# Reordering SyncE's transfers and the router's update inside a one-core attention tower kernel

### What is the reference?

```python
h = embedding(x)
xn = layernorm(h)
light = windowed_attention(layernorm(xn) * g + b)     # 8 heads, window 64, all 8192 rows
def coor_descent(s, k):                               # 20 rounds, one after the other
    b = -s
    for _ in range(20):
        a = cur * (log(k) - logsumexp((s + b) / cur))
        b = -relu(s + a)
        cur = max(cur * 0.7, 0.03)
    return exp((s + a + b) / cur)
idx, gain = top_k(coor_descent(xn @ route_tok, 288), 256)    # queries and keys, per sequence
heavy = full_attention(xn[idx_q], xn[idx_kv])         # 257 keys with the null key
h = h + light + scatter(heavy, null elsewhere)
# recurrent layer: gates from layernorm(h) and the state c, over 4 steps of 2048 columns
c = sigmoid(x wf + c uf + bf) * c + sigmoid(x wi + c ui + bi) * tanh(x wc + c uc + bc)
out = h + tanh(x wo + c uo + bo)
```

### What does the change do?

Four things. (1) SyncE issues the load of a `stage` tile and the copy of the values `vw` for tile g + 3 ahead of the stores of normalised rows in its round g; before, the values went a round later, behind the stores. (2) In a descent tile, ScalarE does the logarithm after the copy `xT` instead of ahead of it, and VectorE does the update of round i in the first slot of the next tile (for the last round, ahead of the search's first test). (3) The lists go to DRAM at tile 56 and come back at tile 57; the positions are masked at tile 58 instead of 57, and SyncE no longer waits for the lists to land. (4) The state products move from step 26 of the heavy stage to step 35, the last, behind the last output product.

```diff
--- before.py
+++ after.py
@@ -481,6 +481,8 @@
                     extra.act_end(act)
                 if xt:
                     act_xT(act, g + 4)
+                if extra and extra.act_last:
+                    extra.act_last(act)
 
             def dve_max(dve, n, u, mask):
 
@@ -555,7 +557,7 @@
 
             class Extra:
 
-                pe_early = early_taken = None
+                pe_early = early_taken = act_last = None
                 pe_proj = pe_mid = act_early = act_mid = act_end = None
                 dve_1 = dve_2 = dve_3 = dve_4 = dve_5 = dve_proj = dve_mid = None
                 saves = None
@@ -759,10 +761,30 @@
 
             DS = 7
 
+            def descend_update(dve, i):
+
+                base = i * DS
+                dve.wait_ge(ln_done, i + 1)
+                dve.wait_ge(v, base + 1)
+                nc.vector.scalar_tensor_tensor(out=nega[:], in0=lse[:], scalar=dtab[:, 1, bass.ds(i, 1)], in1=shift[:],
+                                               op0=ALU.mult, op1=ALU.add).then_inc(v, 1)
+                dve.wait_ge(v, base + 2)
+                nc.vector.tensor_tensor(work[:], score_in[:], bc(nega[:]), ALU.subtract).then_inc(v, 1)
+                nc.vector.tensor_tensor(mk[:], smax[:], nega[:], ALU.min).then_inc(v, 1)
+                dve.wait_ge(v, base + 4)
+
+                nc.vector.scalar_tensor_tensor(out=negu[:], in0=work[:], scalar=0.0, in1=score_in[:],
+                                               op0=ALU.max, op1=ALU.subtract).then_inc(v, 1)
+
+                nc.vector.tensor_scalar(gt[:], work[:], 0.0, None, ALU.min).then_inc(v, 1)
+                dve.wait_ge(v, base + 6)
+                nc.vector.tensor_tensor(work[:], negu[:], bc(mk[:]), ALU.add).then_inc(v, 1)
+                dve.wait_ge(v, base + 7)
+                nc.vector.tensor_copy(carry[:, 15:16], mk[:, 0:1]).then_inc(diff_ready, 1)
+
             def descend(i):
 
                 e = Extra()
-                base = i * DS
 
                 def exps(act):
                     act.wait_ge(diff_ready, i + 1)
@@ -779,25 +801,9 @@
                     nc.scalar.activation(lse[:], lsum[:], ACT.Ln).then_inc(ln_done, 1)
                     nc.scalar.activation(table_in[:], ident[:, 0:1], ACT.Exp)
 
-                def update(dve):
-                    dve.wait_ge(ln_done, i + 1)
-                    dve.wait_ge(v, base + 1)
-                    nc.vector.scalar_tensor_tensor(out=nega[:], in0=lse[:], scalar=dtab[:, 1, bass.ds(i, 1)], in1=shift[:],
-                                                   op0=ALU.mult, op1=ALU.add).then_inc(v, 1)
-                    dve.wait_ge(v, base + 2)
-                    nc.vector.tensor_tensor(work[:], score_in[:], bc(nega[:]), ALU.subtract).then_inc(v, 1)
-                    nc.vector.tensor_tensor(mk[:], smax[:], nega[:], ALU.min).then_inc(v, 1)
-                    dve.wait_ge(v, base + 4)
-
-                    nc.vector.scalar_tensor_tensor(out=negu[:], in0=work[:], scalar=0.0, in1=score_in[:],
-                                                   op0=ALU.max, op1=ALU.subtract).then_inc(v, 1)
-
-                    nc.vector.tensor_scalar(gt[:], work[:], 0.0, None, ALU.min).then_inc(v, 1)
-                    dve.wait_ge(v, base + 6)
-                    nc.vector.tensor_tensor(work[:], negu[:], bc(mk[:]), ALU.add).then_inc(v, 1)
-                    dve.wait_ge(v, base + 7)
-                    nc.vector.tensor_copy(carry[:, 15:16], mk[:, 0:1]).then_inc(diff_ready, 1)
-                e.act_early, e.dve_2, e.act_mid, e.dve_5 = exps, sums, logs, update
+                e.act_early, e.dve_2, e.act_last = exps, sums, logs
+                if i:
+                    e.dve_1 = lambda dve: descend_update(dve, i - 1)
                 e.pe_mid = lambda pe: pe_sum(pe, ps_mid, i + 1, sum_in)
 
                 def take(dve):
@@ -995,19 +1001,21 @@
                 e.act_end = lambda act: squares(act, b)
                 return e
 
-            def sp_lists(sp):
+            def sp_lists_out(sp):
 
                 sp.wait_ge(list_out, 2)
                 sp.dma_start(list_idx.rearrange("(r h l) o -> h r (l o)", r=R, h=16), lists_i[:]).then_inc(list_saved, 16)
                 sp.dma_start(list_gain.rearrange("(r h l) o -> h r (l o)", r=R, h=16),
                              lists_f[:, :, 16:32]).then_inc(list_saved, 16)
+
+            def sp_lists_back(sp):
+
                 sp.wait_ge(list_saved, 32)
                 with nc.allow_non_contiguous_dma(reason="2048 list entries, one per partition"):
                     for h in range(KSEL // P):
                         for src, dst in ((list_idx, sel_idx), (list_gain, sel_gain)):
                             sp.dma_start(dst[:, :, h], src.rearrange("(r h p) o -> h p (r o)", r=R, p=P)[h]
                                          ).then_inc(list_back, 16)
-                sp.wait_ge(list_back, 64)
 
 
             T_MAX = 21
@@ -1028,7 +1036,7 @@
                     return search(3 * (g - T_SEARCH), g - T_SEARCH)
                 if g < T_LISTS:
                     return (select_1, select_2, select_3, select_4)[g - T_SELECT]()
-                if g == T_LISTS + 1:
+                if g == T_LISTS + 2:
                     return positions()
                 if g >= NT - (B - 1):
                     return routed(g - (NT - (B - 1)))
@@ -1078,15 +1086,16 @@
                     for n in range(2):
                         sp.sem_inc(staged[n], 32 - 16 * n)
                     sp_v(sp, 1)
+                    sp_v(sp, 2)
                     for g in range(NT):
-                        if g + 2 <= NT:
-                            sp_v(sp, g + 2)
                         if g < NT - 3:
                             if (g + 3) % EB == 0 or g == 0:
                                 sp.wait_ge(xn_saved, 16 * ((g + 3) // EB + 1))
                             sp_stage(sp, g + 3, g + 3)
                         if g == 0:
                             sp_xn(sp, 1)
+                        if g + 3 <= NT:
+                            sp_v(sp, g + 3)
                         e = extra_of(g)
                         if e and e.saves is not None:
                             sp_hn(sp, e.saves, e.saves % 2)
@@ -1112,7 +1121,9 @@
                                     src = ap["null_v"][0].rearrange("(c e) d -> e d c", e=2)[e]
                                     sp.dma_start(dst, src).then_inc(h_weights, 16)
                         if g == T_LISTS:
-                            sp_lists(sp)
+                            sp_lists_out(sp)
+                        if g == T_LISTS + 1:
+                            sp_lists_back(sp)
                     sp.wait_ge(null_saved, 16 * B)
 
                 @block.gpsimd
@@ -1222,6 +1233,7 @@
                         dve_tile(dve, g, k, masks[:, edge, :].rearrange("p (b j) -> p b j", j=DH), extra, qkv)
 
                     def first_test():
+                        descend_update(dve, ITERS - 1)
                         nc.vector.memset(carry[:, 14:15], 0.0).then_inc(score_args, 1)
                         dve.wait_ge(score_done, 1)
                         dve_test(dve, 0)
@@ -1263,10 +1275,10 @@
                 names = [(n, b + 1) for n in AHEAD[i]] if b + 1 < B else []
                 if step == 2:
                     names.append(("null", 0))
-                if step == 26:
-                    names.append(("state", 0))
                 if step >= 7 and (step - 7) % HC == 0:
                     names.append(("out", (step - 7) // HC))
+                if step == LAST - 1:
+                    names.append(("state", 0))
                 return names
 
             sides, nth = {-1: [(n, 0, m) for m, n in enumerate(FRONT)]}, {}
```

### What does the profiler show before the change?

One profiled execution on the slowest core, in us unless ns is written; L12 is line 12 of the kernel. 1 busy time (PEld: TensorE's weight loads), 2 busy tenths in 40 slices (PEclk: granted clock), 3 DMA queues, 4 the chain that ended last, 5 costly groups with the idle time before them and its releaser, 6 DMA issues. The chain is left out here.

```text
span 1451.6 us, 36858 instructions
## 1 busy us (share of the span) xinstructions
PE 1356.2 (93%) x14470; PEld 1004.1 (69%) x14470; DVE 869.6 (60%) x3341; ACT 737.6 (51%) x2091; POOL 275.0 (19%) x308
## 2 busy tenths in 40 slices
PE   5788999999999999999989997999799999999996
PEld 4677888888888888888878884555444645546444
DVE  5778788876566665676765455565445435545322
ACT  2666677776777777645443554445321312313212
POOL 6787000000000000000000340234350330511102
PEclk9899999999999999999999999999899999999998
DMA  7444232323111111111101221001140120420101
GB/s 203 139 141 130 58 93 93 93 93 93 29 29 35 35 35 30 28 35 35 33 25 25 68 67 62 2 15 27 28 78 0 60 56 0 93 23 14 44 0 58
DMA packets 74819, 80.13 MB, mean 55 GB/s; under 512 B 16672, under 2 KB 68256, under 8 KB 74528
## 3 DMA queue, kind: packets, MB, share of 16 engines
q1 hardware_dynamic: 67232, 58.47, 13.7%
q0 software_dynamic: 7424, 19.41, 6.4%
HBM read 34.84 MB, written 26.23 MB: 42 GB/s over the span
## 5 line engine op out<-in xcount | busy, mean ns | idle before, releaser
L453 ACT ACTIVATE prob<-prob,nmx 128x192 f32<-128x192 f32 x512 | 226.4, 444 | 145.2 <-DVE nmx L496 145.1
L288 PE MATMUL ps_a<-xT,wqkv 128*128 128x128 f32 x2048 | 268.4, 286 | 23.4 <-ACT xT L431 20.1
L288 PEld LDWEIGHTS ps_a<-xT,wqkv 128*128 128x128 f32 x2048 | 247.0, 197 | 35.6 <-ACT xT L431 26.3
L1820 ACT ACTIVATE fgates<-fps_g,fbias 128x512 f32<-128x512 f32 x96 | 62.2, 686 | 243.1 <-PE fps_g L1764 125.3
L1753 PE MATMUL fps_g<-fxT,fw 128*128 128x512 f32 x384 | 170.8, 602 | 8.4 <-DVE fxT L1846 4.9
L492 DVE CUSTOM_DVE_ANT_0 prob<-ps_sim,masks 128x192 f32<-128x192 f32 x512 | 151.8, 353 | 5.8 <-issue 5.7
L1753 PEld LDWEIGHTS fps_g<-fxT,fw 128*128 128x128 f32 x384 | 73.3, 193 | 100.4 <-issue 95.5
L1764 PE MATMUL fps_g<-fcT,fw 128*128 128x512 f32 x288 | 125.6, 593 | 0.0
L356 PE MATMUL ps_cd<-wo,oT 128*128 128x256 f32 x512 | 121.2, 380 | 0.8 <-DVE oT L520 0.8
L297 PE MATMUL ps_b<-wqkv,xT 128*128 128x512 f32 x256 | 120.8, 594 | 0.0
L325 PE MATMUL ps_pT<-ident,prob 128*128 128x128 f32 x768 | 109.9, 279 | 4.5 <-DVE probT L500 3.8
(11 more groups left out here) (248 smaller groups left out, 2379.8 us busy)
## 6 DMA issues: line engine op xcount, KB each, us to landing
vw<-vn SPq DMA_DIRECT2D x256, 64.0 KB
norm_rows<-h_wqo SPq DMA_DIRECT2D x16, 512.0 KB
light_rows<-h_rows SPq DMA_DIRECT2D x16, 512.0 KB, 3.2
out<-fy SPq DMA_DIRECT2D x32, 256.0 KB, 2.1
stage<-light_rows SPq DMA_DIRECT2D x61, 128.0 KB, 2.6
fw<-in_ffn_w SPq DMA_DIRECT2D x1, 2048.0 KB, 7.4
wqkv<-in_wqkv SPq DMA_DIRECT2D x3, 512.0 KB, 4.7
h_wkv<-in_table,idc POOLq DMA_INDIRECT x64, 3.9
```

What stands on the lines that cost most here:

```text
L288: i = nc.tensor.matmul(ps[:, m * P:(m + 1) * P], wqkv[:, c, col + m * P:col + (m + 1) * P], xT[:, c, :], start=(c == 0), stop=(c == DC - 1))
L453: i = nc.scalar.activation(prob[:, u, :, h, :], prob[:, u, :, h, :], ACT.Exp, bias=nmx[:, u, h:h + 1], scale=SCALE, accum_out=den[:, at:at ...
L1820: nc.scalar.activation(gates[:, q, :], ps_g[:, m * 3 + q, :], ACT.Tanh if q == 2 else ACT.Sigmoid, bias=(bias if b else bias0)[:, q, m:m + ...
```

### What were the times without the change?

| what | value |
|---|---|
| time, median of three runs (lowest, highest) | 1447.8 us (1441.1, 1451.78) |
| profiled execution: time, span | 1453.77 us, 1451.6 us |
| TensorE products busy | 1356.2 us, 93% of the span |
| VectorE, ScalarE, GpSimd busy | 869.6, 737.6, 275.0 us |
| granted TensorE clock, mean | 0.98 |
| from one descent tile to the next | 12.95 us |
| TensorE waiting for `xT` in the descent (345 to 600 us) | 3.5 us, 20 times |
| the same in tiles 0 to 20 (60 to 345 us) | 12.2 us, 6 times |
| TensorE waiting for the values `vw` in tiles 0 to 20 | 1.3 us, 2 times |
| a round's update on VectorE (line 785 to 799) | 553.38 to 554.98 us, 1.6 us |
| TensorE waiting at the search's first tile | 1.0 us |

### Faster or slower?

Slower: a run takes 0.95% more time than it did.

The changed kernel took 1459.44 us (median; 1453.14 to 1471.67) where the kernel before, in the same comparison, took 1448.67 us: ratio 1.0095, 95% interval 1.0058 to 1.0132, so 10.8 us slower by the medians. By the means, without one execution of the kernel before that took 3253.47 us, it is 1460.7 against 1447.0 us, 13.7 us slower. The profiled execution of the changed kernel has a span of 1451.5 us, nearly that of the kernel before (1451.6 us): single executions scatter in the tiles ahead of the descent (the descent's first sum came at 341.2 us in the kernel before, at 331.9 us in a kernel with the same code up to there, and at 330.8 us in the changed kernel), so the stages have to be compared one by one.

A forecast was written before the change was run, and what follows sets the result against it. The prediction took TensorE to bound the kernel. Its terms, +8.4 us (descent), +2.5 (search's first tile), -1.3 (values), 0 (lists) and -1 (state products), summed to +8.6 us: 1456 us, between 1445 and 1465.

The forecast's parts named there:

- slack on ScalarE: Descent tile: the q copy ends 0.95 us early; the probT copy would start 1.55 us later, the q copy end at 6.82.
- the loss per tile: Descent: TensorE loses 0.60 us and gains 0.18, so 0.42 us a tile, +8.4 us in 20 tiles.
- gain from the earlier input copy: Descent tile: the logarithm behind the input copy removes TensorE's wait of 0.18 us, 3.5 us over 20 tiles.
- loss against that: Descent tile: TensorE, ready at 6.22 us, waits for the q copy until 6.82 and loses 0.60 us.
- The search's first tile: First tile of the search: the last update of 1.6 us and the test follow the late logarithm, +2.5 us.
- The state products: Heavy stage: 2.74 us of TensorE return at its end, where VectorE must wait; with disturbed steps around them, -1 us net.
- The values ahead of the stores: SyncE's transfers: issuing the values ahead of the stores saves the two waits, -1.3 us.
- The long waits of the embedding tiles: Embedding tiles: the long waits for the input copy come from late normalisation and stay.
- The lists in two steps: The lists return a tile later, but their gathers still end before the heavy stage: 0.

### Why was the prediction right, and where two of its terms were not?

**The main cause.** The kernel got slower by about 11 us because the logarithm, moved behind the input copy (ScalarE's copy `xT`), holds ScalarE for 2.93 us at the head of the next tile, where TensorE soon needs ScalarE's `probT` and `qT` copies. Of these 2.93 us, two loads of function tables take 1.28 us each. A descent tile went from 12.95 to 13.45 us. Over 20 tiles that is 10.0 us; the first tile of the threshold search, which follows the descent, added 17.84 - 14.53 = 3.3 us; the heavy stage gave 2 to 3 us back. The sum is +10 to +11.5 us; the medians differ by 1459.44 - 1448.67 = 10.8 us, the means by 13.7. With the logarithm and the update moved and all else as before the kernel took 1460.7 us against 1449.5 (ratio 1.010); with all else changed and these two as before it took 1446.3 us (ratio 0.999, not to be told from 1); with only the update moved 1448.5 us (ratio 0.9996); with the whole change but a scaled copy in place of the logarithm, so that no table is loaded, 1444.6 us (ratio 0.9955), and there the descent tile took 12.50 us.

**The step that decided, slack on ScalarE.** The q copy (ScalarE's copy `qT`) empties the PSUM bank that the k product writes next. The prediction put this copy's slack at 0.95 us and the shift of ScalarE's work at 1.55 us less a wait of 0.18 that falls away, and so saw the q copy end 6.82 us after the transposes. In the trace of the changed kernel it ends at 557.25 + 0.57 = 557.82, 6.85 us after the transposes' end at 550.97. That held, and with it the loss per tile: 0.42 us forecast, 0.50 measured. The term was 8.4 us for 20 tiles, the traces give 10.0.

**Both halves of that term were too small.** The prediction split the 0.42 us into a loss of 0.60 and a gain of 0.18. The net was close although both were too small, because only the end of the q copy counts: the k product starts behind it, wherever TensorE would otherwise have been.

| in a descent tile | predicted | measured | from |
|---|---|---|---|
| gain from the earlier input copy | 0.18 us | 0.44 us | transposes to k product: 6.78 before, 6.34 with the table loads gone |
| loss against that | 0.60 us | 0.94 us | 6.34 with the table loads gone, 7.28 in the changed kernel |
| net | +0.42 us | +0.50 us | 6.78 to 7.28 |

The recorded idle time of 0.18 us understated the wait for the input copy: with the copy early, the q product starts 2.29 us after the transposes' start instead of 2.63, and its 16 products take 1.95 us instead of 2.05. In the kernel before, with the transposes' start at 552.84, these rows were (timeline of PE, 545 to 575 us):

```profile
555.47 2.05 PE L288 MATMUL ps_a<-xT,wqkv 128*128 128x128 f32 x16 [0.18 <-ACT xT L431]
557.45 0.67 PE L335 MATMUL ps_cd<-probT,vw 64*64 64x128 f32 x16
```

On the other side the prediction did not name the wait for `probT`: in the changed kernel the products with the values start 4.66 us after the transposes' start, with the table loads gone 4.17, which is 0.49 us of the 0.94; the q copy takes the other 0.45.

**The search's first tile.** Forecast +2.5 us, measured +3.3 us. The last update waits 2.15 us for the logarithm, and TensorE waits 1.51 and 1.66 us in that tile. Up to the products with the values the tile is 1.96 us longer than before (7.78 against 5.82 us from the transposes), and behind them another 1.35 us (10.06 against 8.71). In this second part the granted clock from 599.6 to 603.8 us was 0.59 on the mean, near the lower of its two levels (1.2 of 2.4 GHz), where it was 1.00 in the same tile before the change. The k product of that tile, changed and then before (timelines of PE, 576 to 625 and 590 to 625 us):

```profile
601.79 2.72 PE L288 MATMUL ps_a<-xT,wqkv 128*128 128x128 f32 x16
```

```profile
599.65 2.05 PE L288 MATMUL ps_a<-xT,wqkv 128*128 128x128 f32 x16
```

The forecast had no term for the clock, and for the waits alone it was high.

**The state products.** Forecast -1 us, measured -2 to -3 us. From the end of the light stage to the start of the recurrent one, three executions with these products in step 26 took 157.8, 156.3 and 159.1 us, and three with them last took 156.0, 154.4 and 153.6 (the last without the logarithm, so with other values in the descent): means of 157.7 and 154.7. In the traces of the kernel before and the changed one the difference is 1.8 us: step 26 and what follows it is 3.6 us shorter, the end of the stage 2.0 us longer. The clock is part of it: right behind the 24 one-column products of step 26 the granted clock was 0.51, the lower of its two levels (1.2 GHz), for 1017.3 to 1020.5 us, and groups of products there took 1.12 us instead of 0.66. The forecast gave the slowed steps no figure of their own. The same step in the changed kernel, where no state products come between, reads (timeline of PE, 1000 to 1062 us):

```profile
1016.64 0.66 PE L1506 MATMUL hps_p<-ident,hprob 128*128 128x128 f32 x4
1017.22 0.66 PE L1526 MATMUL hps_v<-hprobT,hval 128*64 128x128 f32 x8
```

And in the kernel before, right behind the state products (timeline of PE, 1008 to 1022 us):

```profile
1017.32 1.12 PE L1514 MATMUL hps_v<-hprobT,hval 128*64 128x128 f32 x8
...
1019.53 1.12 PE L1494 MATMUL hps_p<-ident,hprob 128*128 128x128 f32 x4
```

At the end of the stage, too, the products are not free: VectorE waits 2.16 us for them (timeline of DVE, 1040 to 1056 us).

```profile
1046.75 0.17 DVE L1578 TENSOR_TENSOR fbias<-hps_x,fbias 128x6 f32<-128x6 f32 x1 [2.16 <-PE hps_x L1382]
```

**The values ahead of the stores.** SyncE issues the copy of the values earlier. Forecast -1.3 us; not settled. The waits for the values were 1.0 to 1.3 us in three executions with the old order of transfers, and with the new order none, none and 0.9 us. The long waits of the embedding tiles for the input copy stayed, as forecast (in the changed kernel one of 3.0 and four of 1.24 to 1.25 us after 130 us). The descent's first sum came at 341.2, 336.1 and 331.9 us in three executions with the old order of transfers and at 330.8, 333.3 and 331.9 us with the new one, so a gain of 1 us is lost in the scatter. No run had this order alone.

**The lists in two steps.** Forecast 0, and 0 in the trace: counted from the lists' copy on VectorE, the positions come 12 us later (37.5 instead of 25.2 us), but from that copy to the table load for the light stage's last square root it is 97.3 us in both kernels.

**Where luck helped the sum.** The prediction added its terms to +8.6 us. The descent and the search's first tile together cost 2.4 us more than forecast, and the state products gave back 1 to 2 us more; these errors partly cancel. The forecast of the time, 1456 us against 1459.4 measured, is in part for that reason closer than its terms.

**The price of the logarithm's block.** The Trainium skill, page "ScalarE: Activation LUTs", section "What ACT_TABLE_LOAD costs", gives a load of about 1283 ns and a drain of about 1380 ns for each switch of set. The load agrees with the trace (1.28 us, lines 801 and 802); a drain of that size is not there, since the logarithm starts 1.30 us after the load began, and the two switches with their two activations fit in 2.93 us.

### What carries over to other kernels?

Before a block is moved behind a copy that the busiest engine waits for, read what that engine needs next from the same queue: here about half of the logarithm's block had run in ScalarE's idle time ahead of the input copy (1.58 us are idle there now). Moved behind that copy, it made the start of the `probT` copy 1.7 us later and the end of the q copy, which had 0.95 us of slack, 1.4 us later. So a long block on an engine that runs in order is best put where the engine would wait anyway; compare the block's length with the slack of every copy behind it, not only of the copy that it delays now. Read a late copy's price from start to start of the waiting engine's work, against a kernel without the delay: the recorded idle time showed 0.18 us here where 0.44 us were to be had.

### What did the runs show of the hardware?

A table load took 1.28 us, and the activation behind it started at once (1.30 us after the load began); the logarithm and the exponential each needed a load in every one of the 20 rounds; two switches and two small activations hold ScalarE for 2.93 us, and without the loads the same place in the order takes one activation of 0.20 us. In three executions the 24 products of one column each, in step 26, were followed by 3.2 us at a granted clock of 0.50 or 0.51, although TensorE was busy in the records all through them (2.80 of 2.80 us in the kernel before).
